# Column groups for small products, adapter bounds read during an earlier product, and base products placed among auxiliary steps

**Profile.** How to read it: one execution, slowest core, us unless ns; L and a number is a source line. 1 busy time by engine, 2 the same in 40 slices (tenths; PEclk the granted TensorE clock), 3 DMA queues, 4 the chain that set the end, 5 groups by cost and what they waited for, 6 DMA issues and landing times.

```text
span 1005.7 us, 9973 instructions
## 1 busy us (share of the span) xinstructions
PE 923.0 (92%) x3113; PEld 482.9 (48%) x3114; DVE 573.4 (57%) x882; ACT 389.4 (39%) x444; POOL 84.8 (8%) x124
## 2 busy tenths in 40 slices
PE   0499967998899999999999999999899999898998
PEld 0496437997344444444444444444344344353433
DVE  7889977888999999898761000001114133157254
ACT  2025637887777777676741010000012122241200
POOL 4100007600000000000000000014001101100000
PEclk9999997999999999999999999998999999999989
DMA  6862234651000000000010010060100000002022
GB/s 224 288 228 106 105 116 160 229 208 44 22 21 17 29 29 0 30 29 1 0 40 0 1 54 1 0 197 0 43 0 1 0 1 0 1 0 43 0 84 83
DMA packets 32927, 61.17 MB, mean 61 GB/s; under 512 B 5842, under 2 KB 8226, under 8 KB 31666
## 3 DMA queue, kind: packets, MB, share of 16 engines
q1 hardware_dynamic: 32178, 60.50, 17.5%
q0 software_dynamic: 704, 0.10, 0.1%
HBM read 51.07 MB, written 8.47 MB: 59 GB/s over the span
## 4 chain that ended last, share of the span: by engine, by line
PE 74%; DVE 17%; issue 3%; ACT 3%; ACTq 2%; DMA 1%; DVEq 1%; SPq 0%
PE ps L785 72%; DVE acc L1310 5%; DVE T L1310 2%; ACT above L636 2%; DVE W2T L1310 1%; PE ps L825 1%; ACTq L655 1%; DVE raw L1288 1%; DVE amax L1281 1%; DVE W2T L1152 1%; PE ps L1015 1%; DVE X L1377 1%; DVE W2T L1158 1%; DVEq L1373 0%; DVE W2T L1155 0%
## 5 line engine op out<-in xcount | busy, mean ns | idle before, releaser
L636 ACT ACTIVATE above<-raw,cst 128x1024 bf16<-128x1024 f32 (+2 forms) x225 | 272.6, 1232 | 143.6 <-DVE acc L1310 54.2
L785 PE MATMUL ps<-Yp,W3T 128*128 (+2 forms) x888 | 190.5, 369 | 15.6 <-DMA W3T<-in_wa 13.9
L785 PE MATMUL ps<-Up,W1T 128*128 128x512 f32 (+1 forms) x352 | 161.1, 601 | 3.9 <-DVE Yp L1410 3.9
L1310 DVE SCALAR_TENSOR_TENSOR acc<-above,acc 128x1024 f32<-128x1024 bf16 (+2 forms) x112 | 148.1, 1323 | 24.8 <-ACT above L636 15.3
L785 PEld LDWEIGHTS ps<-Yp,W3T 128*128 128x128 f32 (+1 forms) x888 | 123.9, 194 | 76.3 <-issue 74.1
L785 PE MATMUL ps<-Up,W2T 128*128 128x512 f32 (+1 forms) x352 | 158.2, 592 | 0.0
L1310 DVE SCALAR_TENSOR_TENSOR T<-above,T 128x1024 f32<-128x1024 bf16 (+1 forms) x84 | 114.4, 1361 | 13.1 <-ACT above L636 10.2
L785 PE MATMUL ps<-X,W3T 128*128 128x512 f32 (+1 forms) x256 | 114.8, 608 | 0.6 <-DVE Yp L1589 0.6
L785 PEld LDWEIGHTS ps<-Up,W1T 128*128 128x128 f32 (+1 forms) x352 | 66.2, 191 | 86.3 <-issue 86.1
L785 PEld LDWEIGHTS ps<-Up,W2T 128*128 128x128 f32 (+1 forms) x352 | 66.0, 188 | 85.0 <-issue 85.0
L785 PEld LDWEIGHTS ps<-X,W3T 128*128 128x128 f32 (+1 forms) x256 | 49.2, 194 | 64.8 <-issue 62.9
(11 more groups left out here) (287 smaller groups left out, 761.1 us busy)
## 6 DMA issues: line engine op xcount, KB each, us to landing
W3T<-in_wa SPq DMA_DIRECT2D x11, 1024.0 KB, 5.4
raw<-in_w SPq DMA_DIRECT2D x20, 256.0 KB, 3.0
W3T<-kpad SPq DMA_DIRECT2D x9, 512.0 KB, 3.8
Up<-in_xconv SPq DMA_DIRECT2D x4, 1024.0 KB, 10.5
X<-in_xT SPq DMA_DIRECT2D x1, 4096.0 KB, 23.4
xkeep<-X SPq DMA_DIRECT2D x4, 1024.0 KB, 4.5
X<-xkeep SPq DMA_DIRECT2D x4, 1024.0 KB, 8.9
W3T<-in_wa SPq DMA_DIRECT2D x5, 768.0 KB, 4.6
```

The costliest lines, as they stand in the source:

```text
L636: nc.scalar.activation(above[0:h, m % 2, 0:w], raw[0:h, u % 2, 0:w], ACT.Relu, scale=STEEP, bias=cst[0:h, C_BND + i:C_BND + i + 1]).then_i ...
L785: return nc.tensor.matmul(o, l, r, start=start, stop=stop, **kw)
L1310: V.scalar_tensor_tensor(out=ac, in0=src, scalar=float(STEPS[i]), in1=ac, op0=ALU.min, op1=ALU.add).then_inc(s["m_used"], 1)
```

**Timings so far.**

| what | before |
|---|---|
| median of 3 runs | 1004.11 us |
| the profiled execution: its own time / its span | 1007.43 us / 1005.7 us |
| TensorE matmuls busy (PE) | 923.0 us, 92% of the span |
| VectorE (DVE) / ScalarE (ACT) / GpSimd (POOL) busy | 573.4 / 389.4 / 84.8 us |
| chain that ended last, by engine | PE 74%, DVE 17% |
| mean granted clock of TensorE | 0.977 |
| TensorE busy, 86.0 to 143.2 us (FFN 0) | 56.95 of 57.20 us |
| TensorE busy, 143.2 to 157.0 us | 0.00 of 13.80 us, granted clock 0.67 |
| TensorE busy, 157 to 261 us (adapters) | 100.21 of 104.00 us; DVE 89.10, ACT 81.75 |
| TensorE busy, 725 to 903 us (layer 2) | 168.49 of 178.00 us |
| TensorE busy, 903 to 1005 us (layer 3) | 93.19 of 102.00 us |

**Computes.**

```python
# layer 0: a convolution with a generated kernel, then a dense product with scaled 8-bit weights
K = 2.0 * einsum('hn,hnl->hl', Cs, exp(P)).real        # 32 kernels of 512 taps, from 64 modes each
y = (conv(u_masked, K) + u_masked * D) * mask
x = x + y @ (weight_fp8 * weight_scale).T
# layer 1: one of 16 adapter matrices for each block, then a gated product with 4-bit weights
x = x + ffn1(einsum('bij,bkj->bik', x, weight[adapter_ids]))
# layer 2: base + gated low-rank products; queries against 128 slots, top 8, softmax
base = x @ W.T;  logits = x @ Wr.T + bias              # 8 experts, two of them gated
h = einsum('btd,erd->bter', x, A)                      # 8 x 16 ranks
c2 = base + 2.0 * einsum('bter,bte,eor->bto', h, gates, B)
query = c2 @ Wq.T                                      # 64 columns
aux = softmax(top8(query)) @ aux_values @ Wvd.T @ Wvu.T
x = x + c2 + gate * aux
# layer 3: a gate from a mean over each block, then a base product and a gated low-rank product
x = x + g * (x @ W.T) + low_rank(g * x) + b
```

**Modification.** Five things are changed. The products that make layer 0's kernels, the logits of layer 2 and its queries are written to separate column groups of TensorE (four groups of 32 columns, or two of 64). The logits of the next span move ahead of `l2b`, and its 4 small transposes become one. TensorE and ScalarE read the adapters' bounds during FFN 0, VectorE gathers 4 blocks and GpSimd 12 before its loop. Two of layer 3's base products run between the first and the second eight auxiliary products, in banks 2 and 3. Some of VectorE's small preparations move behind the products of the gated layer, and the `level` steps are dealt out a little differently.

```diff
-GX = 8
+GX = 4
...
-        NCV, NF0, NAD = 10, 28, 57
-        UP_A = 17
+        NCV, NF0, NAD = 10, 26, 57
+        UP_A = 18
...
-        BANKS3 = [4, 5, 6, 7, 2, 3, 0, 1]
+        BANKS3 = [2, 3, 6, 7, 4, 5, 0, 1]
...
 # SyncE: the generated kernels are stored in four parts, not two
-            for half, got in enumerate(("l_kpa", "l_kpb")):
-                r = slice(half * S // 2, (half + 1) * S // 2)
-                sp.wait_ge(s["d_k"], half + 1)
-                sp.dma_start(kr[:, r, :], ksb[:, r, :]).then_inc(s[got], 16)
-            sp.wait_ge(s["l_kpa"], 32)
+            sp.wait_ge(s["d_k"], 1)
+            for q in range(4):
+                sp.dma_start(kr[:, q * HQ:(q + 1) * HQ, :], ksb[q * 32:q * 32 + LA, :, :]).then_inc(s[f"l_kp{q}"], 16)
+            sp.wait_ge(s["l_kpz"], 16)
...
 # GpSimd: gather
-            first = [pool.value_load(order[0:1, GX + i:GX + i + 1], min_val=0, max_val=NB - 1) for i in range(8)]
+            first = [pool.value_load(order[0:1, GX + i:GX + i + 1], min_val=0, max_val=NB - 1) for i in range(12)]
...
-            with pool.Fori(GX // 4 + 2, NB // 4) as t:
+            with pool.Fori(GX // 4 + 3, NB // 4) as t:
...
 # ScalarE: bounds among the levels of FFN 0
+            bounds = []
             for k in range(K_FFN0[-1]):
                 level(k)
                 if k == LEV + 9:
                     evac_quant(0)
+                if k == NCV:
+                    act.wait_ge(s["d_ord"], 1)
+                if k >= NCV and len(bounds) <= ADAPT:
+                    a = len(bounds)
+                    bounds.append(act.value_load(order[0:1, NB + a:NB + a + 1], min_val=0, max_val=NGR))
+            act.sem_inc(s["ad_out"], NG)
             evac_quant(1)
-            act.wait_ge(s["d_ord"], 1)
-            act.sem_inc(s["ad_out"], NG)
-            bounds = [act.value_load(order[0:1, NB + a:NB + a + 1], min_val=0, max_val=NGR) for a in range(ADAPT + 1)]
...
-                nc.scalar.activation(qT[0:BOT, :], ps[0:BOT, 0, :], ACT.Copy).then_inc(s["a_q"], 1)
+                nc.scalar.activation(qT[0:BOT, 0:TW // 2], ps[0:BOT, 1, 0:TW // 2], ACT.Copy)
+                nc.scalar.activation(qT[0:BOT, TW // 2:], ps[BOT:, 1, 0:TW // 2], ACT.Copy).then_inc(s["a_q"], 1)
...
 # TensorE: kernels of layer 0
-            for h in range(S):
-                last = mm(ps[0:LA, 6 + h // 16, (h % 16) * LC:(h % 16 + 1) * LC], pc[:, h, :], trig[:, h, 0:LC],
-                          True, True)
-                if h % (S // 2) == S // 2 - 1:
-                    last.then_inc(s["p_k"], 1)
+            pe.wait_ge(s["d_kz"], 1)
+            for i in range(HQ):
+                for q in range(4):
+                    h = q * HQ + i
+                    last = mm(ps[q * 32:q * 32 + LA, 6, i * LC:(i + 1) * LC], pc[:, h, :], trig[:, h, 0:LC], True, True)
+            last.then_inc(s["p_k"], 1)
...
 # TensorE: bounds among the products of FFN 0
+                if n < TB * DC - 1:
+                    bounds += [pe.value_load(order[0:1, NB + a:NB + a + 1], min_val=0, max_val=NGR)
+                               for a in range(len(bounds), min(len(bounds) + 2, ADAPT + 1))]
             pe.wait_ge(s["ad_out"], NG)
             pe.sem_inc(s["p_ad"], 1)
-            bounds = [pe.value_load(order[0:1, NB + a:NB + a + 1], min_val=0, max_val=NGR) for a in range(ADAPT + 1)]
...
 # TensorE: layer 2, in functions of their own (before, all in gates)
+            def logits(tb):
                 if tb >= 2:
                     pe.wait_ge(s["a_q"], tb - 1)
                 for c in range(DC):
-                    last = mm(ps[0:E, 1, :], l2r[:, c, :], X[:, c, tok(tb)], c == 0, c == DC - 1)
+                    for t in range(NT):
+                        last = mm(ps[32 * t:32 * t + E, 1, 0:P], l2r[:, c, :], X[:, c, tile(tb, t)], c == 0, c == DC - 1)
                 last.then_inc(s["p_lgt"], 1)
+            def rank_in(tb):
                 for c in range(DC):
                     last = mm(ps[:, 0, :], l2a[:, c, :], X[:, c, tok(tb)], c == 0, c == DC - 1)
                 last.then_inc(s["p_ha"], 1)
+            def turn_logits(tb):
                 pe.wait_ge(s["a_lgt"], tb + 1)
-                for t in range(NT):
-                    last = nc.tensor.transpose(ps[:, 2, t * E:(t + 1) * E], lgT[:, t * P:(t + 1) * P], ident[0:E, 0:E])
-                last.then_inc(s["p_lg"], 1)
+                nc.tensor.transpose(ps[:, 2, 0:P], lgT, ident).then_inc(s["p_lg"], 1)
...
                 last.then_inc(s["p_gx"], 1)
+                if tb + 1 < TB:
+                    logits(tb + 1)
                 pe.wait_ge(s["d_hg"], tb + 1)
                 for oc in range(DC):
                     last = mm(ps[:, 4 + oc, :], l2b[:, oc * P:(oc + 1) * P], hgx, False, True)
                 last.then_inc(s["p_c2"], 1)
                 if tb + 1 < TB:
-                    gates(tb + 1)
+                    rank_in(tb + 1)
+                    turn_logits(tb + 1)
                 pe.wait_ge(s["a_c2"], tb + 1)
-                if tb + 1 < TB:
-                    pe.wait_ge(s["a_ha"], tb + 2)
+                pe.wait_ge(s["a_lgt"], min(tb + 2, TB))
                 for c in range(DC):
-                    last = mm(ps[0:BOT, 0, :], l2q[:, c, :], Y[:, c, tok(tb)], c == 0, c == DC - 1)
+                    for half in range(2):
+                        o = tb * TW + half * TW // 2
+                        last = mm(ps[half * BOT:(half + 1) * BOT, 1, 0:TW // 2], l2q[:, c, :], Y[:, c, o:o + TW // 2],
+                                  c == 0, c == DC - 1)
...
 # TensorE: layer 3 (aux is the product that the loop held before)
-            for n in range(TB * DC):
+            def aux(n):
...
+            for n in range(2 * DC):
+                aux(n)
             pe.wait_ge(s["l_l3w"], 16)
             def base(n):
-                if n < 4:
+                if n < 2:
+                    pe.wait_ge(s["a_zt"], n + 3)
+                    pe.wait_ge(s["d_yd"], n + 3)
+                    pe.wait_ge(s["d_x3"], DC)
+                elif n < 6:
                     pe.wait_ge(s["d_x3"], TB * DC - 4 + BANKS_AUX.index(BANKS3[n]) + 1)
...
+            base(0)
+            base(1)
+            for n in range(2 * DC, TB * DC):
+                aux(n)
             for tb in range(TB):
                 spread_gate(tb)
-            base(0)
-            base(1)
             base(2)
...
 # VectorE: the kernels of layer 0 in one step
+            V.tensor_tensor(ksb, ps[:, 6, 0:HQ * LC].rearrange("p (h c) -> p h c", c=LC), kdk, ALU.add).then_inc(s["d_k"], 1)
...
-            for half in range(2):
-                r = slice(half * S // 2, (half + 1) * S // 2)
-                dve.wait_ge(s["p_k"], half + 1)
-                link(V.tensor_copy(ksb[:, r, :], ps[0:LA, 6 + half, :].rearrange("p (h c) -> p h c", c=LC)))
-                V.tensor_tensor(ksb[0:1, r, 0], ksb[0:1, r, 0], sm[0:1, 5, r], ALU.add).then_inc(s["d_k"], 1)
```

More of the change, by code:

```diff
@@ L138, in build @@
         n0 += 2 * S * LA
-        ksb = w2f[0:LA, n0:n0 + S * LC].rearrange("p (h m) -> p h m", h=S)
-        n0 += S * LC
+        HQ = S // 4
+        ksb = w2f[:, n0:n0 + HQ * LC].rearrange("p (h m) -> p h m", h=HQ)
+        kdk = w2f[:, n0 + HQ * LC:n0 + 2 * HQ * LC].rearrange("p (h m) -> p h m", h=HQ)
+        n0 += 2 * HQ * LC
         sm = w2f[:, n0:n0 + 32 * S].rearrange("p (k h) -> p k h", h=S)
@@ L260, in build @@
         bst = tiles(NT, 8)
-        lgT = cut(TW, E)
+        lgT = cut(P)
         vf = above[:, :, :].rearrange("p a b -> p (a b)").bitcast(f32)
@@ L299, in build @@
         s = {}
-        for n in """l_zq g_xs d_nrm m_ready m_used g_nrm d_xs p_w16 a_rk a_v2 p_rke a_kk g_pad d_wz p_va a_va p_lgt a_lgt l_l3 a_w16 d_w16 d_ak d_rmx a_fo g_x2 l_cst l_s4 l_s5 l_w0 l_u l_x l_len l_ids l_kpa l_kpb l_keep l_back l_strip0 l_strip1 l_strip2 l_strip3 l_strip4 l_raw0 l_raw1 l_wa0 l_wa1 l_wa2 l_late l_prep l_l3w
+        for n in """l_zq g_xs d_nrm m_ready m_used g_nrm d_xs p_w16 a_rk a_v2 p_rke a_kk g_pad d_wz p_va a_va p_lgt a_lgt l_l3 a_w16 d_w16 d_ak d_rmx a_fo g_x2 l_cst l_s4 l_s5 l_w0 l_u l_x l_len l_ids l_kpz l_kp0 l_kp1 l_kp2 l_kp3 l_dsk g_dsk d_kz l_keep l_back l_strip0 l_strip1 l_strip2 l_strip3 l_strip4 l_raw0 l_raw1 l_wa0 l_wa1 l_wa2 l_late l_prep l_l3w
                 l_sml l_diag l_bm l_out d_sl
@@ L425, in _ @@
                 sp.dma_start(sm[r, 4, :], A["C_im"]).then_inc(s["l_s5"], 16)
-            sp.dma_start(sm[0:1, 5, :], A["Dskip"].partition_broadcast(1)).then_inc(s["l_s5"], 16)
             sp.dma_start(leni[:, 0, :], A["len0"].partition_broadcast(P)).then_inc(s["l_len"], 16)
@@ L458, in _ @@
             sp.wait_ge(s["d_zp0"], 1)
-            sp.dma_start(kv[:, 0:PAD], zpad).then_inc(s["l_kpa"], 16)
-            kr = kv[:, PAD:KROW].rearrange("h (a c) -> a h c", a=LA)
-            for half, got in enumerate(("l_kpa", "l_kpb")):
-                r = slice(half * S // 2, (half + 1) * S // 2)
-                sp.wait_ge(s["d_k"], half + 1)
```

(66 more changed lines are left out.)

**After the run.** Faster: a run takes 3.3% less time than it did.

The changed kernel takes 970.99 us (median of 4 runs, 970.15 to 972.08) beside 1004.92 us for the kernel before in the same runs: a ratio of 0.9667, 95% interval 0.9646 to 0.9689.

The account below looks back on a forecast made before the run. TensorE was taken to bound the kernel in layers 2 and 3. Gains of 8, 14, 4, 7 and about 1 us sum to 34 us, less 3 us for new waits: 973 us, range 964 to 987 us.

Parts of the forecast that it names:

- 8 us forecast for the adapters: Between FFN 0 and the adapters: bounds read during FFN 0 and VectorE's smaller load start ScalarE earlier; 8 us reach the end.
- 14 us from column groups: Layer 2: logits fall to about 1.8 us, queries to about 1.9 us, saving 3.5 us a span, 14 us in all.
- 4 us from order: Layer 2: logits under the wait of 0.95 us and no wait of 0.44 us give 4 us over three spans.
- 7 us from filling a wait and the slow second half of the auxiliary products: Layer 3: two base products move into the 3.45 us wait and the VectorE-paced second half, taking 7 us from behind the gate.
- Kernel generation and the moved preparations: Kernel generation and VectorE's moved small preparations: together claimed to give about 1 us.
- The 3 us taken off for new waits: Whole kernel: 3 us deducted from the summed gain of 34 us for waits the change might add.

**Why the prediction was right in its total, and where its terms were not.**

The forecast was 973 us in a range of 964 to 987 us; measured were 970.99 us beside 1004.92 us. The main cause of the fall is that layer 2's narrow products run side by side in column groups of TensorE (each group a strip of 32 or 64 columns of the array): with the logits and queries made full-width again the kernel took 985.49 us, 14.5 us more. The second cause is the two base products of layer 3 amid the auxiliary ones: put back behind the gate, they cost 7.35 us (978.34 us). Putting the next span's logits back behind the gated low-rank products (`l2b`) cost 3.2 us more by the medians (974.22 us). Put back one at a time, these three come to 25.1 us of the 33.9 us. That the total came out within 2 us of the forecast is in part luck: 8 us forecast for the adapters did not come there, and gains beyond the forecast, by the profiled executions some 6.7 us behind the adapters in layer 1 and 4.5 us in layer 2, made up for them.

- **Layer 2, forecast 14 us from column groups and 4 us from order.** Right in mechanism, and near in size. The forecast rested on row groups, eight instructions in 1.14 us instead of 3.60 us, and expected the logits to be held back to 1.8 us by weight loads. They were not: 32 instructions take 1.06 us, and the queries about 5.58 - 3.60 = 1.98 us. What the forecast did not see is the fourth span, where the queries gain nothing: behind a wait of 1.97 us they and the next product take 7.22 us at a granted clock of 0.76, and took 7.28 us full-width at 1.00. By the profiled executions layer 2 became 22.5 us shorter, of which the two runs account for 17.7 us. Most of the remainder is seen in the trace: 1.3 us of waits for ScalarE before the queries are gone, and stay gone in both of these runs, and in the kernel before the first sixteen matmuls took 10.06 us, which began at a granted clock of 0.50, where the kernel with full-width products put back took 7.23 us for the same ones. The Trainium skill, "TensorE: Matmul & The Clock Gate", in its Part 3 on packing small matmuls, gives 2.38 times for three column groups and says that matmuls in different tiles of the array run concurrently; the trace agrees, with 3.60 to 1.06 us, 3.4 times, for four groups.
- **Layer 3, forecast 7 us from filling a wait and the slow second half of the auxiliary products, which VectorE was said to pace.** Right in size, and half right in mechanism. The wait is VectorE's: with the two base products put back behind the gate, TensorE again stood 3.46 us for it. The slow second half is not. In that kernel it took 9.88 us instead of 7.03 us with no idle time of TensorE, at a granted clock of 0.71 instead of 1.00. With the two products in the place of the wait the clock stayed at 1.00, and the gate began to spread at 899.17 us instead of 898.81 us, so that nearly all of their 7 us came off the work behind it.
- **The adapters, forecast 8 us at the end of their stage from earlier reads and a smaller gather.** This step failed. The start did come forward by 11.5 us (157.05 to 145.52 us), with no loss in FFN 0, which TensorE ends at the same time. But the last transposes before the gated products began at 243.49 us against 243.31 us before. The change also moved two decoding levels (steps in which ScalarE and VectorE decode the 4-bit weights) out of FFN 0, and that spent the lead. Levels are dealt out by adapter: ahead of the copies of the last adapter that has blocks (14) stand the levels up to number 36 + 53 = 89 in the changed kernel, and up to 38 + 53 = 91 before; the level that completes the sixth unit of weights is number 90. It so fell behind the copies of that adapter, and TensorE waited 4.60 us for it through VectorE and ScalarE. With only the levels put back the transposes began at 233.54 us and the kernel took 965.29 us, 5.7 us less than the changed one. With the levels and the late reads both put back it took 971.56 us: under the old levels early reads are worth 6.3 us, not far from the forecast. With only the late reads put back it took 969.66 us: under the new levels they are worth nothing. The forecast treated the two levels as relief for VectorE at FFN 0's end and did not follow where they went. No run puts the smaller gather back alone.
- **What layer 1 gave instead.** Layer 2 still starts 6.7 us sooner. The third gated product waited 3.90 us for VectorE and then ran its first eight matmuls at a lowered clock, in 5.37 us; it now waits for nothing and takes 3.60 us. Part of that is given back: the first gated product takes 5.72 instead of 4.65 us, at a granted clock of 0.61 instead of 0.78, and a new wait of 0.79 us for ScalarE stands at 389.83 us. A further 3.3 us are the clock alone: sixteen matmuls of unchanged code at the end of the gated layer took 9.85 us before, at a granted clock of 0.71, and 7.13 us after, at 1.00, and the small preparing products just ahead of them differ by the rest. With only the levels put back the sixteen took 10.08 us. No run isolates what set the clock there, so this part is seen and not explained. TensorE before and then after:

```profile
263.80 5.37 PE L785 MATMUL ps<-Up,W1T 128*128 128x512 f32 x8 [3.90 <-DVE Yp L1410]
...
695.38 9.85 PE L785 MATMUL ps<-Up,W3T 128*128 128x512 f32 x16
```

```profile
261.12 3.60 PE L805 MATMUL ps<-Up,W1T 128*128 128x512 f32 x8
...
691.36 7.13 PE L805 MATMUL ps<-Up,W3T 128*128 128x512 f32 x16
```

- **Kernel generation and the moved preparations, forecast about 1 us.** The 64 matmuls of kernel generation fell from 3.60 to 1.05 us, and FFN 0 began at 86.14 us instead of 86.17 us, so they gave nothing. VectorE waited for GpSimd's small copy until 36.65 us, the first product of the convolution waited for a transfer until 43.62 us (42.93 us before), and FFN 0 waited for VectorE. The preparations that were moved behind the gated layer were 1.4 us of VectorE's work just ahead of the third gated product; with the old levels and the preparations moved, the wait there was 2.08 us and not 3.90 us. No run moves them back alone.
- **The 3 us taken off for new waits** were too few in the adapters and not needed in layers 2 and 3.

**What to carry to other kernels.**

Narrow products (8 to 64 output columns) on an engine that bounds the stage are worth placing in separate column groups: it costs an index change, and it gave 3.4 times for four groups of float32 and 1.8 times for two (3.60 to 1.98 us), except where the clock fell behind a wait. When work is dealt out in fixed parts beside a loop, check where the last part lands after shifting it: two levels shifted by one adapter cost 5.7 us here, nearly all that the earlier register reads could save. And measure a bundled change with each part undone, since here one part cost 5.7 us inside a change that gained 34 us.

**What the runs showed of the hardware that was not expected.**

The clock behind a wait went with the kind of product that followed. In layer 2's fourth span TensorE waits 1.97 us for ScalarE in every kernel. In the six kernels with narrow queries, the queries and the product behind them took 7.22 us, at a granted clock of 0.76; in the two with full-width queries they took 7.28 us, at 1.00. The code up to that wait is not the same in all of them, so the cause is not shown.

Nor was the clock after one and the same wait always the same. TensorE stands still for 3.47 us before layer 2's first product in each of these kernels. Stretches of the time thereafter, in the kernel before, the changed one and the one with full-width products (columns: length, then busy time of PE, PEld, DVE, ACT and POOL, granted clock, DMA share, GB/s):

```profile
725.80:731.00 5.20, 5.13 (x7) 0.81 (x8) 1.46 (x15) 0.00 (x0) 0.00 (x0) 0.50 0.22 82
```

```profile
719.10:724.00 4.90, 4.87 (x37) 2.42 (x38) 1.45 (x14) 0.28 (x1) 0.00 (x0) 0.65 0.25 95
```

```profile
718.30:723.00 4.70, 4.64 (x11) 1.27 (x12) 1.46 (x15) 0.59 (x1) 0.00 (x0) 1.00 0.30 114
```

At 0.50, the lower level of 1.2 GHz, it ran on in one, at the full 2.4 GHz in another, and at a mean of 0.65 in the third. The first and the last of these begin with the same eight full-width products. Differences of 2 to 3 us in single stretches can therefore come from the clock alone, and are not to be credited to an edit.

Twelve gathering copies of GpSimd took 3.02 us in the kernel with the levels and the reads put back, where VectorE had only small steps for the first 1.9 us and then nothing; no copy took more than 0.34 us. In the changed kernel they took 7.17 us, and single copies up to 1.37 us: there VectorE went on, from 146.11 us, to its levels, which read two tensors from SBUF (spans of GpSimd are rough). The Trainium skill, "GPSIMD Engine Reference", section 2, says that GpSimd's one SBUF read port and one write port are shared with VectorE; the two times agree with that, though no run tried it by itself. The timeline of the changed kernel:

```profile
146.11 8.94 DVE L1350 SCALAR_TENSOR_TENSOR acc<-above,acc 128x1024 f32<-128x1024 bf16 x7
...
150.84 3.81 PE L805 MATMUL ps<-Yp,W3T 128*128 x32 [1.51 <-POOL Yp L594]
```

By these times VectorE's earlier levels slow the gather, and the 1.51 us that TensorE waits for it at 150.84 us fall into that time. The 2.43 us before its first group do not: that wait ends at 145.52 us, before the levels begin.

Between FFN 0 and the adapters ScalarE stood 8.83 us before and 9.69 us with the reads and levels put back, where it reads seventeen registers from SBUF: 0.52 to 0.57 us each, if all of that time is theirs. On TensorE, among the products of FFN 0, the same reads cost no time that the trace shows: it is busy 56.95 us there in both kernels.
